# Paired codes for the one-hots, weights as three bf16 parts, and a later gather in a graph-network kernel

### What does this kernel compute?

```python
# layer 0 (complex, run twice): a node's sum over its 66 sorted neighbours
for k in range(deg):
    out = out + w[1 + k] * h[nbrs[:, k]]
# layer 1: graph convolution, norm by degree
agg = segment_sum(dis[row] * dis[col] * h[row], col)
# layer 2: segment maximum of differences, then an FFN
seg_max = segment_max(h[src] - h[dst], dst)
# layer 3: weighted graph convolution
messages = (x @ W)[col] * (deg_inv_sqrt[row] * ew * deg_inv_sqrt[col])[:, None]
return segment_sum(messages, row)
```

### Which lines change?

1. ScalarE writes each number of a group twice, side by side, so that VectorE's one-hot instruction reads every bf16 operand in pairs of neighbouring elements instead of one element repeated. The code one-hot is 76 wide instead of 75, so that it is even; TensorE reads 75 of it.
2. In the last layer the edge weights are split on VectorE into three bf16 parts. A pack then has one code one-hot, one low one-hot and three products (all bf16) instead of one product (f32), and 18 bf16 matmuls instead of 6 in f32.
3. The first layer's rows are no longer split on GpSimd. TensorE computes each pair of tiles three times, takes off the parts already rounded (with a negated identity), and ScalarE rounds what is left to bf16 as it takes it out of PSUM.
4. GpSimd's gather of whole rows in the second graph layer waits for the last one-hot of that layer. The gather in the last layer has no such wait.
5. The FFN weights are loaded later, since their memory holds a pack in the meantime; other memory is laid out anew.

```diff
+        doubled_memory = sb("doubled_memory", [P, 2, 5 * WP * PACK * 2], BF16)
...
+        GC = RS * PACK
+        doubled = [doubled_memory[:, i, 0:4 * GC].rearrange("p (k c two) -> p k c two", k=2, two=2) for i in range(2)]
...
+        of_chunks = [sort_memory[:, a:a + 5 * HALF].bitcast(BF16).rearrange("p (k n) -> p k n", k=5) for a in KIND_AT]
+        turned_again = [[of_chunks[i][0:CE, k, :] for k in range(2)] for i in range(2)]
+        weight_parts = [of_chunks[i][:, 2:5, :] for i in range(2)]
+        weights_turned = [shared[:, a:a + CHUNKS0] for a in (8192, 8192 + CHUNKS0)]
...
+        doubled_weighted = [doubled_memory[:, i, :].rearrange("p (k c two) -> p k c two", k=5, two=2) for i in range(2)]
+
+        WLOW, WCODE = PACK * P, PACK * CW
+        WMEMORY = (WLOW + 4 * WCODE) // 2
 
         def weighted_pack(m, a):
-            return (m[:, a:a + WLOW].rearrange("p (c f) -> p c f", c=PACK),
-                    m[:, a + WLOW:a + WLOW + WCODE].rearrange("p (c f) -> p c f", c=PACK),
-                    m[:, a + WLOW + WCODE:a + WLOW + WCODE + WCODE // 2].bitcast(BF16).rearrange("p (c f) -> p c f", c=PACK))
-
-        wpacks = [weighted_pack(flat(m), a) for m in (R1, R3) for a in (0, WLOW + WCODE + WCODE // 2)]
+            bits = m[:, a:a + WMEMORY].bitcast(BF16)
+            return (bits[:, 0:WLOW].rearrange("p (c f) -> p c f", c=PACK),
+                    bits[:, WLOW:WLOW + 3 * WCODE].rearrange("p (k c f) -> p k c f", k=3, c=PACK),
+                    bits[:, WLOW + 3 * WCODE:WLOW + 4 * WCODE].rearrange("p (c f) -> p c f", c=PACK))
...
+        pair_parts = [(k - part, part) for k in range(PAIR_JOBS + 2) for part in range(3) if 0 <= k - part < PAIR_JOBS]
+        ajobs += [("pair", j, part) for j, part in pair_parts]
...
-            done = [0]
-
-            def split(ins):
-
-                done[0] += 1
-                ins.then_inc(split_step, 1)
-                pool.wait_ge(split_step, done[0])
-
-            for j in range(-(-T // 2)):
-                a, b = 2 * j, min(2 * j + 2, T)
-                whole = stage_pair[:, a:b, :]
-                high, mid, low = (part[:, a:b, :] for part in split_pair)
-                pool.wait_ge(a_taken, AJ["pair", j] + 1)
-                split(pool.tensor_copy(high, whole))
-                split(pool.tensor_tensor(whole, whole, high, ALU.subtract))
-                split(pool.tensor_copy(mid, whole))
-                pool.tensor_tensor(low, whole, mid, ALU.subtract).then_inc(split_done, 1)
...
+            pool.wait_ge(pack_ready[OH - 1], 2 * (2 * RG * RS // OH))
             gather_whole_rows(0)
             edge_gathers()
...
+            pe.wait_ge(neg_ready, 1)
+            for j, part in pair_parts:
+                b = a_bank(("pair", j, part))
+                if part:
+                    pe.wait_ge(a_taken, AJ["pair", j, part - 1] + 1)
                 for t in range(2 * j, min(2 * j + 2, T)):
                     o = b[:, (t % 2) * 256:(t % 2) * 256 + 256]
                     pe.matmul(o, cols_of(T2, t), coef[0][:, 0:2, :].rearrange("p a f -> p (a f)"), start=True, stop=False)
                     mm = pe.matmul(o, cols_of(T3, t), coef[0][:, 2:4, :].rearrange("p a f -> p (a f)"),
-                                   start=False, stop=True)
+                                   start=False, stop=part == 0)
+                    for above in range(part):
+                        mm = pe.matmul(o, neg_ident[:, :], split_pair[above][:, t, :], start=False, stop=above == part - 1)
                 mm.then_inc(a_ready, 1)
...
-                                   packs[i % OH][1][0:CE, c, :], start=True, stop=True)
+                                   packs[i % OH][1][0:CE, c, 0:CT], start=True, stop=True)
...
-                pe.wait_ge(wcode_ready[n % WRING], n // WRING + 1)
+                pe.wait_ge(wcode_ready[n % WRING], 3 * (n // WRING) + 3)
                 if n >= CBANKS:
                     pe.wait_ge(wtaken, n - CBANKS + 1)
                 for c in range(PACK):
-                    mm = pe.matmul(bank[4 + n % CBANKS][:, c * CT:(c + 1) * CT], low[0:CE, c, :], code[0:CE, c, :],
-                                   start=True, stop=True)
+                    for k in range(3):
+                        mm = pe.matmul(bank[4 + n % CBANKS][:, c * CT:(c + 1) * CT], low[0:CE, c, :], code[0:CE, k, c, 0:CT],
+                                       start=k == 0, stop=k == 2)
...
+            for j, part in pair_parts:
+                a, b = 2 * j, min(2 * j + 2, T)
+                take(("pair", j, part), split_pair[part][:, a:b, :].rearrange("p t f -> p (t f)"), width=256 * (b - a))
...
+            def double(turned_pair, g, i, first=False):
+
+                own = bass.ds(g * GC, GC)
+                for k, v in enumerate(turned_pair):
+                    act.activation(doubled[i][0:CE, k, :, :], v[0:CE, own].rearrange("p (c o) -> p c o", o=1)
+                                   .to_broadcast((CE, GC, 2)), ACT.Copy).then_inc(doubled_ready, 1)
+
+            act.wait_ge(a_taken, AJ["code", -(-MT // 4) - 1] + 1)
+            double(turned0, 0, 0)
...
             take_counts(0, 0)
+            double(turned0, 2, 0)
             take_counts(1, 1)
             take_sums(0, 0, 0)
...
+            def double_weighted(q):
+                kind, g = divmod(q, WG)
+                a, n = g * WP * PACK, len(packs_of(q)) * PACK
+                act.activation(doubled_weighted[q % 2][0:CE, :, 0:n, :], of_chunks[kind][0:CE, :, a:a + n]
+                               .rearrange("p k (c o) -> p k c o", o=1).to_broadcast((CE, 5, n, 2)), ACT.Copy)\
+                    .then_inc(wdoubled_ready, 1)
+
+            act.wait_ge(turned_loaded, 64)
+            act.wait_ge(parts_ready, 1)
+            double_weighted(0)
+            act.wait_ge(parts_ready, 2)
             for q in range(2 * WG):
+                if q + 1 < 2 * WG:
+                    double_weighted(q + 1)
...
-            each_low = iota_bf[0:CE, :].rearrange("p (o c) -> p o c", o=1).to_broadcast((CE, PACK, P))
-            each_code = iota_bf[0:CE, 0:CT].rearrange("p (o c) -> p o c", o=1).to_broadcast((CE, PACK, CT))
-
-            def one_hots(turned_pair, packs, n, u):
-                own = bass.ds(n * PACK, PACK)
-                for v, each, out_ap, width in ((turned_pair[0], each_low, packs[u][0], P),
-                                               (turned_pair[1], each_code, packs[u][1], CT)):
-                    v = v[0:CE, own].rearrange("p (c o) -> p c o", o=1).to_broadcast((CE, PACK, width))
-                    dve.tensor_tensor(out_ap[0:CE, :, :], v, each, ALU.is_equal).then_inc(pack_ready[u], 1)
-
-            for u in range(OH):
-                one_hots(turned0, packs0, u, u)
-            with dve.Fori(1, RG * RS // OH) as m:
-                for u in range(OH):
-                    dve.wait_ge(built, m * OH + (u - OH + 1))
-                    one_hots(turned0, packs0, m * OH + u, u)
+
+            def each(width):
+                return iota_bf[0:CE, 0:width].rearrange("p (o f two) -> p o f two", o=1, two=2)\
+                    .to_broadcast((CE, PACK, width // 2, 2))
+
+            def pairs(out_ap):
+                return out_ap[0:CE, :, :].rearrange("p c (f two) -> p c f two", two=2)
+
+            def values(pair, width):
+
+                return pair.rearrange("p c (o two) -> p c o two", o=1).to_broadcast((CE, PACK, width // 2, 2))
+
+            def one_hots(i, packs, n, u):
+                own = slice(n * PACK, (n + 1) * PACK)
+                for k, width in enumerate((P, CW)):
+                    dve.tensor_tensor(pairs(packs[u][k]), values(doubled[i][0:CE, k, own, :], width), each(width), ALU.is_equal)\
+                        .then_inc(pack_ready[u], 1)
+
+            def group_of_one_hots(i, packs, g, before, skip=0):
+
+                dve.wait_ge(doubled_ready, g * 2 + 2)
+                for n in range(skip, RS):
+                    if before is not None or n >= OH:
+                        dve.wait_ge(built, g * RS + (n - OH + 1))
+                    one_hots(i, packs, n, n % OH)
+
+            group_of_one_hots(0, packs0, 0, None)
+            group_of_one_hots(1, packs0, 1, 0)
+            with dve.Fori(1, RG // 2) as h:
+                group_of_one_hots(0, packs0, h * 2, 0)
+                group_of_one_hots(1, packs0, h * 2 + 1, 0)
+            group_of_one_hots(0, packs0, RG - 1, 0)
...
+            group_of_one_hots(1, packs1, RG, 0, skip=OH)
...
+            with dve.Fori(0, RG // 2) as h:
+                group_of_one_hots(0, packs1, h * 2 + (RG + 1), 0)
+                group_of_one_hots(1, packs1, h * 2 + (RG + 2), 0)
...
-            def weighted_one_hots(n):
-                kind, i = divmod(n, WPACKS)
+            def weighted_one_hots(q, n):
+                kind = q // WG
                 low, code, found = wpacks[n % WRING]
-                own = slice(i * PACK, (i + 1) * PACK)
-
-                def values(row, width):
```

(119 more changed lines are left out.)

### What did one profiled run look like?

How to read it: one execution, slowest core, us unless ns; L and a number is a source line. 1 busy time by engine, 2 the same in 40 slices (tenths; PEclk the granted TensorE clock), 3 DMA queues, 4 the chain that set the end, 5 groups by cost and what they waited for, 6 DMA issues and landing times.

```text
span 3417.5 us, 39425 instructions
## 1 busy us (share of the span) xinstructions
PE 2131.6 (62%) x13469; PEld 1645.9 (48%) x13469; DVE 2778.4 (81%) x4173; ACT 638.3 (19%) x1150; POOL 1266.2 (37%) x1094
## 2 busy tenths in 40 slices
PE   4000699999957626333333333333585999999996
PEld 3000355555523314323222322222355999999996
DVE  8999999324999954888887888897438899989998
ACT  2000333200034401111111111111121222223221
POOL 4200300230009923777777777777540000003000
PEclk8555699997989965555555555555685999989998
DMA  1000121141400002555555555555400000001000
GB/s 47 0 0 13 60 102 68 44 167 46 170 7 14 0 19 72 150 155 148 150 151 152 149 147 150 148 147 153 98 25 0 1 1 1 1 1 40 1 1 20
DMA packets 158386, 240.99 MB, mean 71 GB/s; under 512 B 68579, under 2 KB 85621, under 8 KB 155822
## 3 DMA queue, kind: packets, MB, share of 16 engines
q10 hardware_dynamic: 59328, 108.03, 9.9%
q0 software_dynamic: 32832, 60.12, 7.6%
q1 hardware_dynamic: 66093, 71.03, 6.2%
HBM read 154.90 MB, written 84.17 MB: 70 GB/s over the span
## 4 chain that ended last, share of the span: by engine, by line
PE 38%; POOL 25%; DVE 21%; issue 12%; DMA 3%; ACT 0%; DVEq 0%; POOLq 0%; SPq 0%; ACTq 0%
POOL shared L607 19%; PE bank L1017 13%; PE bank L1024 8%; PE bank L769 6%; POOL T L634 6%; DVE sort_memory L1396 3%; DVE sort_memory L1397 3%; PE bank L772 3%; DMA shared<-table,idx 2%; PE bank L690 1%; PE bank L692 1%; PE bank L745 1%; DMA idx<-m_dram 1%; DVE sort_memory L1383 1%; DVE sort_memory L1371 1%
## 5 line engine op out<-in xcount | busy, mean ns | idle before, releaser
L607 POOL DMA_INDIRECT shared<-table,idx x816 | 823.5, 1009 | 350.2 <-issue 242.0
L852 PE MATMUL bank<-ident,shared 128*128 128x128 f32 x816 | 227.5, 434 | 679.4 <-DMA shared<-table,idx 679.4
L634 POOL DMA_INDIRECT T<-row_scan,last_row x50 | 221.6, 4433 | 876.4 <-DMA row_scan<-T 861.8
L1017 PEld LDWEIGHTS bank<-R 99*128 99x128 f32 x4200 | 543.0, 201 | 6.0 <-issue 3.3
L1017 PE MATMUL bank<-R 99*128 99x75 f32 x4200 | 533.3, 281 | 5.2 <-DVE R L1794 3.1
L852 PEld LDWEIGHTS bank<-ident,shared 128*128 128x128 f32 x816 | 146.1, 217 | 760.6 <-DMA shared<-table,idx 756.3
L1575 DVE TENSOR_TENSOR_SCAN shared<-shared,bank 128x512 f32<-128x512 f32 x204 | 261.1, 1280 | 185.5 <-PE bank L852 125.9
L1024 PE MATMUL bank<-shared,R 128*128 128x216 f32 (+1 forms) x1500 | 338.6, 356 | 0.0
L1791 DVE TENSOR_TENSOR R<-sort_memory,iota_bf 99x768 f32<-99x768 bf16 x350 | 334.1, 954 | 0.0
L1180 ACT ACTIVATE shared<-bank 128x512 f32<-128x512 f32 x204 | 121.8, 597 | 962.5 <-PE bank L860 953.5
L1256 ACT ACTIVATE shared<-bank 128x450 f32<-128x450 f32 x350 | 197.2, 563 | 550.3 <-PE bank L1017 550.3
(11 more groups left out here) (344 smaller groups left out, 2837.7 us busy)
## 6 DMA issues: line engine op xcount, KB each, us to landing
shared<-restart_max ACTq DMA_DIRECT2D x208, 256.0 KB, 3.7
scan<-shared ACTq DMA_DIRECT2D x204, 256.0 KB, 3.4
shared<-count_dram SPq DMA_DIRECT2D x10, 2812.5 KB, 9.9
count_dram<-shared SPq DMA_DIRECT2D x7, 2812.5 KB, 8.2
shared<-table,idx POOLq DMA_INDIRECT x816, 3.3
idx<-m_dram SPq DMA_DIRECT2D x204, 2.0 KB
T<-keep_rows SPq DMA_DIRECT2D x2, 1575.0 KB, 6.7
row_scan<-T SPq DMA_DIRECT2D x12, 256.0 KB, 3.1
```

Of the source, the lines that this page charges most:

```text
L607: pool.indirect_dma_start(rows[:, s, j, :], None, table_dram, bass.IndirectOffsetOnAxis(ap=idx[s][:, j:j + 1], axis=0))\
L634: pool.indirect_dma_start(whole_rows[:, t, :], None, row_scan, bass.IndirectOffsetOnAxis(ap=last_row[:, t:t + 1], axis=0))\
L852: mm = pe.transpose(bank[s][:, j:512:4], rows[:, s, j, :], ident[:, :])
L1017: mm = pe.matmul(bank[4 + n % CBANKS][:, c * CT:(c + 1) * CT], low[0:CE, c, :], code[0:CE, c, :], start=True, stop=True)
```

### What were the times without the change?

| what | before |
|---|---|
| time, median of 3 runs | 3419.88 us (3418.05 to 3422.87) |
| profiled execution | 3419.35 us, span 3417.5 us |
| PE busy | 2131.6 us (62%) |
| DVE busy | 2778.4 us (81%) |
| ACT busy | 638.3 us (19%) |
| POOL busy | 1266.2 us (37%) |
| chain that ended last | PE 38%, POOL 25%, DVE 21%, issue 12%, DMA 3% |

### Did it help?

Run time went down by 8.0%.

The changed kernel takes 3149.47 us (median of four, 3145.37 to 3153.68) against 3421.38 us for the kernel before: ratio 0.9199, 95% interval 0.9172 to 0.9226. The profiled execution has a span of 3151.9 us, 265.6 us less than before.

What follows compares the result with a forecast made beforehand. Each stretch had its own limit: VectorE in the sort, TensorE in the first layer, second graph layer and weighted stage. Gains 27 + 15 + 80 + 91, less 9 and 5, made 199 us: 3220 us, range 3165 to 3280.

Steps and rivals of the forecast that it cites:

- price of a small matmul: First layer's 1.45 us pack less six large matmuls at 0.18 us, divided by six: 0.06 us for each small one.
- Sort, 27 us: Sort: without GpSimd's split beside them, VectorE's min and max fall to 0.69 us; 44 slow instructions give back about 27 us.
- First layer, only its first group quicker: First layer: TensorE is full, so the pace stays; only the first group, built before any sums, gains about 15 us.
- Second graph layer, TensorE sets the pace at 0.92 us a pack: Second graph layer: pairs halve VectorE's time, TensorE sets the pace; 150 packs save 72 us, the first group 8.
- The wait of the second graph layer's gather: Second graph layer: the gather hung for the whole stretch anyway, as one instruction, so its new wait costs nothing.
- Weighted stage, 1.85 us a pack: Weighted stage: TensorE needs 1.87 us at most, VectorE 1.6 to 1.8; at 1.85 instead of 2.11, 350 packs save 91 us.
- Splitting the weights, 9 us: Before the weighted stage: splitting the edge weights into bf16 parts costs 9 us.
- The last gather may hang: Last layer: the gather may hang if VectorE has no gaps; 5 of a possible 30 us counted as loss.
- The strongest rival of the prediction: Weighted stage: pairs don't speed VectorE up, a pack needs about 3.0 us, kernel 3690 us; chance of slower 0.07.

### Why the prediction had the direction and the places right and the size too small

The kernel went from 3421 to 3149 us, 8.0% less. **The main cause is that VectorE's bf16 instructions with two inputs cost little more than half as much an element once every operand is read in pairs of neighbours.** With pairs undone and all else kept, the kernel took 3738 us (one run), slower than before: a pack (the one-hots of six chunks of 99 edges) of the second graph layer went back from 0.83 to 1.40 us and a weighted pack from 1.69 to 3.03 us. The 768-element one-hot takes 0.56 us instead of 1.00, the code one-hot 0.39 (456 elements) instead of 0.67 (450). The Trainium skill states the rule for this in "VectorE: DVE Perf Modes", section "What auto-detection actually checks": a two-source operation runs at double rate if every tensor is 16-bit with a step of one. The trace agrees nearly: these two take 0.56 and 0.58 of the time. In the weighted stage the pairs needed the bf16 parts as well: with pairs on the code one-hot but f32 products, TensorE stayed full at 2.09 us a pack and the kernel took 3264 us (one run).

The prediction said 3220 us, 199 us of gain; 272 were measured. The step that failed is its price of a small matmul (75 columns, one chunk's count matrix): 0.06 us, where the runs show 0.034. Through it TensorE was taken for the limit of the weighted stage, and that stage alone gained 71 us more than forecast. Step by step:

- **Sort, 27 us by taking GpSimd's split of the first layer's rows away: right.** The stretch lost 30.7 us; VectorE's min and max fell from 1.2 and 1.4 us to 0.69 where GpSimd had worked beside them. No run put that split back alone, so the cause rests on the two traces.
- **First layer, only its first group quicker: right.** 14.6 us came from the first group, and 0.9 from the 250 us of sums behind it, although VectorE's share there fell from 95% to 58%. TensorE was the limit.
- **Second graph layer, TensorE sets the pace at 0.92 us a pack: a little too slow.** It is 0.83 us, with TensorE 98% busy; the stretch lost 99 us, not 80. The only row given for the 0.92 is TensorE's busy time of 0.96 us a pack before. That time was more than its need: TensorE waited for VectorE then, and each small matmul counted 0.20 us. Where TensorE does not wait, the chain has three large ones (450 columns) in 0.57 us and six small ones in 0.21, together 0.78 us.
- **The wait of the second graph layer's gather for the last one-hot "costs nothing": wrong, by 28 us.** Before, the gather's first instruction lasted 167 us beside one-hots at VectorE's own pace, and the prediction took that for the stretch's nature. With the quicker one-hots TensorE sets the pace there: without the wait all 25 gathers ran beside the one-hots, 1.2 us each, and the kernel took 3121.6 us instead of 3149.5.
- **Weighted stage, 1.85 us a pack from TensorE's need of "1.87 at most": the step that failed most.** The stage lost 162 us, not 91. TensorE needs 1.48 us, measured by taking one product off VectorE while TensorE kept its 18 matmuls; a small matmul costs 0.034 us, not 0.06. The 0.06 was a remainder: a first-layer pack's average over 170 us, 1.45 us, less six large matmuls at an average of 0.18. Both averages were of mixed stretches. The chain of the kernel before shows it, in pieces of its first layer (six large matmuls each):

```profile
434.82 1.14 PE bank L769 x6
436.18 1.14 PE bank L769 x6
...
467.49 1.14 PE bank L769 x6
471.88 1.14 PE bank L769 x6
```

  Packs follow each other in 1.36 us, of which six large matmuls take 1.14 (0.19 each), so six small ones have 0.22 us, 0.036 each. Once a group of 25 packs there is a step of 4.39 us, in which the group's own rows are computed; in the average it was put down to the small matmuls. So VectorE sets the pace, 1.69 us, which lies inside the 1.6 to 1.8 forecast for it. By the start times of the code one-hots an undisturbed pack took 2.10 us before: 349 x (2.10 - 1.69) = 143 us.
- **The other 19 us of that stage** were not forecast at all. Stretches at its start, first two of the kernel before, then one of the kernel after (length, busy and count of PE, PEld, DVE, ACT, POOL, granted clock, DMA):

```profile
2607.00:2640.00 33.00, 30.31 (x142) 30.34 (x143) 30.02 (x49) 6.20 (x11) 0.00 (x0) 0.52 0.01 1
2640.00:2660.00 20.00, 20.00 (x85) 19.61 (x84) 12.39 (x19) 3.38 (x6) 0.00 (x0) 0.51 0.00 0
```

```profile
2477.00:2500.00 23.00, 16.14 (x226) 14.34 (x227) 23.00 (x68) 7.91 (x14) 0.00 (x0) 0.50 0.01 1
```

  The stage begins at the lower clock (1.2 GHz, about half) in both. Before, TensorE was full there, the step from pack to pack rose to 4.0 us once sums ran beside the builds, and the first 25 packs took 62.4 us instead of 52.5: 10 us lost. After, VectorE sets the pace and finished 68 / 5 = 13.6 packs in 23 us, 1.69 us each, as later in the stage; the lower clock costs nothing. In the middle of the stage the clock falls again in both. The code one-hots alone there, in the kernel before (length, busy and count of VectorE, granted clock, DMA):

```profile
3050.00:3100.00 50.00, 11.99 (x19) 0.84 0.14 42
```

  Packs 201 to 225 took 61.7 us there instead of 52.5, with steps of 4.0 us again; after, the same 25 took 43.4 instead of 42.3. That is another 8 us. The traces show both paces; a run with the clock changed was not made.
- **Splitting the weights, 9 us: right.** The split's eight VectorE instructions lasted 8.0 us. The whole way from the second graph layer to the first weighted one-hot grew by 12.8 us; the rest of that was not followed up.
- **The last gather may hang, 5 of a possible 30 us: it did hang.** One gather instruction lasted 224 us, until VectorE's last product, and the way from the last one-hot to the end grew by 26.6 us. The prediction named this and gave it too small a chance, since it took TensorE for the limit; with one product less on VectorE TensorE was the limit, and the same 25 gathers were through 148 us before the last one-hot.

The strongest rival of the prediction, that pairs would not speed VectorE up and the kernel would take 3690 us, is close to what the kernel with the pairs undone took, 3738 us.

### What carries over to other kernels?

Give a two-input VectorE instruction in bf16 its repeated operand doubled in memory, so that the innermost step reads two neighbours; the kernel with that undone took 588 us more here. When a cost is got as a remainder of a window's average, first look at the chain for steps that come once a group, because a small error in it is multiplied by every use (here 18 matmuls a pack and 350 packs). And before a GpSimd gather is put beside a stream of two-input VectorE instructions, ask which engine sets the pace of that stretch: here the gather got through where TensorE did and VectorE had to wait for it.

### What did the runs show of the hardware?

An indirect gather on GpSimd did not slow down in proportion beside VectorE's two-input instructions: it either got through or stood still until they stopped. It stood still where VectorE set the pace: one gather instruction lasted 167 us (kernel before, second graph layer), 224 us (changed kernel, weighted stage) and 413 us (pairs undone, weighted stage), and VectorE shows no idle time beside any of them. It did not slow VectorE: 59 packs were begun in 100 us both before it hung (2700 to 2800 us of the changed kernel) and while it hung (2850 to 2950 us).

It got through where TensorE set the pace. Without the second graph layer's wait 25 gathers took 31 us, and with two products only 34 us. In the kernel before, the last gather ran through its f32 weighted stage at 0.9 to 1.6 us each. VectorE's idle time does not tell the two cases apart: beside the gathers of the second graph layer it was 0.9 of 38 us, and nine gathers passed in 13 us without any. Whether waits too short to show as idle time let them in stays open.

The Trainium skill, "SBUF — State Buffer", section "Who interferes with whom", states that a VectorE instruction with two SBUF inputs contends with a GpSimd instruction that reads SBUF. The traces agree in so far as the gathers, which take their row numbers from SBUF, stood still beside such instructions for up to 413 us. That a read port is what both want was not tested here by itself.
